# Decoder layer on one core: edge steps in other orders, small gate operations as two-tensor forms, last expert products in order

### What does this kernel compute?

```python
# self attention, thresholded
scores = einsum('btd,bsd->bts', x, x) / 16; probs = softmax(scores)
vac = where(probs < 0.01, probs, 0).sum(-1)          # one number per row
sparse = where(probs < 0.01, 0, probs); sparse /= sparse.sum(-1) + 1e-9
x = layernorm(x + sparse @ x + 0.01 * broadcast(vac) @ W.T)
# cross attention, 16 heads of 16
q, k, v = x @ Wq + bq, ctx @ Wk + bk, ctx @ Wv + bv
s = where(mask, -1e15, q @ k.T / 4)
x = layernorm(x + softmax(s) @ v @ Wo + bo)
# mixture of 8 experts, the best 2 by softmax(x @ Wr)
out = sum over the best 2 of p_e * (x @ Wi[e] @ Wo[e])
x = layernorm(x + out)
```

### What was edited?

The loop runs from step 3 to step 27 where it ran from 2 to 28, with its body as it was. The first three and the last four steps are written out anew for all five instruction streams. Some waits are dropped (`move_tail` on x2, `x1_bo` on x1, x1 on `x1_bo`) and others added (`mask`, the cast of the context, the two key casts, the stacking of the first keys). `gate_p` and `top_f` become operations of two tensors. The last tile's `m2` is put into a bank of its own, its products come in the order m0, m1, m2, m3, and five more idle products stand in its `lg`.

```diff
+LAST_MIX = (TILES - 1, "m2")
-FIRST_WHOLE, LAST_WHOLE = 2, BATCH - 4
+FIRST_WHOLE, LAST_WHOLE = 3, BATCH - 5
...
+        def mix_bank(t, name):
+            return psum[:, ST_BANKS[0], :] if (t, name) == LAST_MIX else bank_of[name]
...
 move_tail:
-                    sp.wait_ge(done["x2"], b + 1)
-                    settle(sp)
 stack_keys:
                 if n == 0:
                     sp.wait_ge(done["k_lo0"], b + 1)
                     settle(sp)
+                    sp.wait_ge(done["k_lo1"], b + 1)
+                    settle(sp)
...
 SP, the opening:
-            load_mask(2); load_mask(3); expert_weights(0); expert_weights(1); load_x(2); expert_weights(2)
-            low_queries_out(0); high_queries_out(0); expert_weights(3); expert_weights(4); stack_queries(0, 2)
+            load_x(2); expert_weights(0); expert_weights(1); expert_weights(2); expert_weights(3)
+            load_mask(2); expert_weights(4); high_queries_out(0); low_queries_out(0); stack_queries(0, 0)
...
 GpSimd:
 fill_ones:
                 if k == 0:
-                    pool.wait_ge(done["mask"], 2)
+                    pool.wait_ge(done["ctx_lo"], 2)
                 if k == 1:
-                    pool.wait_ge(done["rstd1"], 2)
-                if k == 2:
                     pool.wait_ge(done["rstd1"], 3)
 x1_bo:
-                pool.wait_ge(done["x1"], b + 1)
 mask:
+                if b >= 2:
+                    pool.wait_ge(max_ready, HEADS * (b - 1))
...
-            mask(0); var1(0); rstd1(0); low_context(0); mask(1); fill_ones(0); low_context(1); var1(1)
-            rstd1(1); fill_ones(1); low_context(2); var1(2); rstd1(2); fill_ones(2); x1_bo(0); x1_bo(1)
-            x1_bo(2); low_context(3); mask(2)
+            low_context(0); var1(0); rstd1(0); low_context(1); fill_ones(0); var1(1); rstd1(1); mask(0)
+            mask(1); low_context(2); var1(2); x1_bo(0); x1_bo(1); rstd1(2); fill_ones(1); fill_ones(2)
+            mask(2); low_context(3); var1(3); rstd1(3); var2(0); x1_bo(2); rstd2(0); x1_bo(3); mask(3)
+            low_context(4)
...
 ScalarE:
 k_hi0:
+                if b >= 1:
+                    act.wait_ge(k_stacked[(b - 1) % STACKS][1], turn(b - 1, 3, STACKS))
 k_hi1:
+                if b >= 1:
+                    act.wait_ge(k_stacked[(b - 1) % STACKS][0], turn(b - 1, 3, STACKS))
 high_context:
+                if b >= 2:
+                    act.wait_ge(done["V2"], b - 1)
...
 VectorE:
 normalize_x1:
-                if b >= 2:
-                    dve.wait_ge(done["x1_bo"], b - 1)
 gate_p:
-                nc.vector.tensor_scalar(gate_probs[:, :], gate_e[:, :], gate_recip[:, :], None, ALU.mult)\
+                nc.vector.tensor_tensor(gate_probs[:, :], gate_e[:, :], gate_recip[:, :].broadcast_to([ROWS, EXPERTS]),
+                                        ALU.mult)\
 top_f:
-                nc.vector.tensor_copy(top_float[:, :], top_index[:, :]).then_inc(done["top_f"], 1)
+                nc.vector.tensor_tensor(top_float[:, :], top_index[:, :], top_index[:, :], ALU.max).then_inc(done["top_f"], 1)
...
 VectorE, the end:
-            stats3(26); mom3(26); cross(27); gate_max(27); normalize_out(26); gate_r(27); gate_p(27)
-            top_p(27); top_i(27); top_f(27); gate_b(27); gate_a(27); gate(27); expert(27, 0); expert(27, 1)
+            stats3(26); cross(27); gate_max(27); mom3(26); gate_r(27); gate_p(27); top_p(27); top_i(27)
+            top_f(27); gate_a(27); gate_b(27); normalize_out(26); gate(27); expert(27, 0); expert(27, 1)
...
 TensorE:
 lg:
+                if t == TILES - 1:
+                    run_idle(5)
 mix_experts:
-                free(name, batch_of(t))
+                if (t, name) == LAST_MIX:
+                    pe.wait_ge(probs_ready, BLOCKS * BATCH)
+                else:
+                    free(name, batch_of(t))
...
-            Sc(0); open_blocks(); sum_attn_w(); PT(0); att(0); x1T_(0); Sc(1); qT(0); PT(1); expert_product(0)
-            expert_product(1); K0(0); sum_values_bias(); att(1); K1(0); V1(0); V0(0); expert_product(2)
+            Sc(0); open_blocks(); sum_attn_w(); PT(0); att(0); x1T_(0); Sc(1); qT(0); expert_product(0)
+            expert_product(1); PT(1); K0(0); sum_values_bias(); K1(0); V0(0); att(1); expert_product(2); V1(0)
...
-            m2(26); m3(26); x2T_(31); run_idle(5); lg(27); m3(27); m0(27); m1(27); m2(27)
+            weigh_values(31, 1); oT(31); m0(26); aT(31); m1(26); Wo(31); m2(26); m3(26); x2T_(31); run_idle(5); lg(27)
+            m0(27); m1(27); m2(27); m3(27)
```

More of the change, by code:

```diff
@@ L72 @@
          "q1", "q_hi0", "q_lo0", "q_hi1", "q_lo1", "K0", "k_hi0", "k_lo0", "K1",
[4 rows of a table removed]
-         "gate_p", "top_p", "top_i", "top_f", "gate_a", "gate_b", "gate", "m0", "m1",
-         "m2", "m3", "stats3", "mom3", "var3", "rstd3", "out")
[3 rows of a table added]
+         "x2T", "x2_hi", "x2_lo", "lg", "cross", "gate_max", "gate_exp", "gate_r", "gate_p",
+         "top_p", "top_i", "top_f", "gate_a", "gate_b", "gate", "m0", "m1", "m2",
+         "m3", "stats3", "mom3", "var3", "rstd3", "out")
 def turn(b, per, buffers):
@@ new lines, in _ @@
+            stack_keys(0, 1); stack_keys(0, 2); stack_keys(0, 3); load_x(3); stack_keys(1, 0)
+            stack_keys(1, 3); high_queries_out(1); neg_max_to_stack(0, 0); low_queries_out(1)
+            stack_keys(1, 2); stack_queries(1, 1); stack_queries(1, 0); stack_queries(1, 2); stack_keys(1, 1)
+            load_context(3); expert_weights(6); neg_max_to_stack(0, 1); load_x(4); high_queries_out(2)
+            low_queries_out(2); stack_keys(2, 0); stack_queries(2, 0); neg_max_to_stack(1, 0)
@@ new lines, in _ @@
+            stack_keys(2, 2); stack_queries(2, 2); stack_queries(2, 1); stack_keys(2, 1); stack_keys(2, 3)
+            neg_max_to_stack(1, 1); expert_weights(7); load_x(5); load_context(4); stack_keys(3, 0)
+            high_queries_out(3); load_mask(3); neg_max_to_stack(2, 0); low_queries_out(3); stack_keys(3, 2)
+            stack_queries(3, 0); stack_queries(3, 1); stack_queries(3, 2); stack_keys(3, 1); stack_keys(3, 3)
+            neg_max_to_stack(2, 1); move_tail(0); load_x(6); load_context(5); move_head(1)
@@ L609, in _ @@
                 at(it + 1, x1_bo)
[L610 to L613, removed]
+            var1(29); rstd1(29); var2(26); rstd2(26); var3(21); rstd3(21); var1(30); rstd1(30); mask(29)
+            low_context(30); var2(27); rstd2(27); x1_bo(29); mask(30); var3(22); rstd3(22); x1_bo(30)
+            low_context(31); var1(31); rstd1(31); mask(31); var2(28); rstd2(28); var3(23); rstd3(23)
+            x1_bo(31); var2(29); rstd2(29); var3(24); rstd3(24); var2(30); rstd2(30); var3(25); rstd3(25)
+            var2(31); rstd2(31); var3(26); rstd3(26); var3(27); rstd3(27)
         @block.scalar
@@ new lines, in _ @@
+            k_hi1(1); q0(1); q1(1); q_hi1(1); q_hi0(1); sparseT(2); nmaxT0(0); lay_mask(0, 0)
+            self_exponent(3); v2(0); high_context(2); high_expert(5); lay_mask(0, 1); v0(1); exponent(0, 0)
+            exponent(0, 1); lay_mask(0, 2); lay_mask(0, 3); v1(1); exponent(0, 2); exponent(0, 3); nmaxT1(0)
+            lay_mask(0, 4); lay_mask(0, 5); ax1T(2); exponent(0, 4); k_hi1(2); exponent(0, 5); lay_mask(0, 6)
+            q0(2); q1(2); q_hi0(2); q_hi1(2); k_hi0(2); exponent(0, 6); sparseT(3); lay_mask(0, 7)
@@ new lines, in _ @@
+            sparseT(30); x2_hi(26); exponent(27, 8); lay_mask(27, 10); nmaxT0(28); exponent(27, 9)
+            lay_mask(27, 11); exponent(27, 10); gate_exp(22); exponent(27, 11); lay_mask(28, 0)
+            lay_mask(28, 1); v2(28); o_sb(27); v0(29); self_exponent(31); exponent(28, 0); exponent(28, 1)
+            attnT(27); v1(29); high_context(30); lay_mask(28, 2); lay_mask(28, 3); nmaxT1(28); exponent(28, 2)
+            exponent(28, 3); lay_mask(28, 4); lay_mask(28, 5); k_hi0(30); ax1T(30); exponent(28, 4)
@@ new lines, in _ @@
+            exponent(28, 5); lay_mask(28, 6); q0(30); lay_mask(28, 7); q1(30); k_hi1(30); exponent(28, 6)
+            exponent(28, 7); lay_mask(28, 8); lay_mask(28, 9); q_hi0(30); sparseT(31); exponent(28, 8)
+            q_hi1(30); lay_mask(28, 10); x2_hi(27); nmaxT0(29); exponent(28, 9); lay_mask(28, 11)
+            exponent(28, 10); exponent(28, 11); v2(29); gate_exp(23); o_sb(28); high_context(31)
+            lay_mask(29, 0); v0(30); v1(30); lay_mask(29, 1); attnT(28); nmaxT1(29); exponent(29, 0)
@@ new lines, in _ @@
+            lay_mask(29, 2); exponent(29, 1); lay_mask(29, 3); exponent(29, 2); lay_mask(29, 4)
+            exponent(29, 3); lay_mask(29, 5); ax1T(31); exponent(29, 4); k_hi0(31); exponent(29, 5)
+            lay_mask(29, 6); k_hi1(31); lay_mask(29, 7); q0(31); exponent(29, 6); q1(31); lay_mask(29, 8)
+            q_hi1(31); q_hi0(31); exponent(29, 7); x2_hi(28); exponent(29, 8); lay_mask(29, 9)
+            lay_mask(29, 10); nmaxT0(30); exponent(29, 9); exponent(29, 10); lay_mask(29, 11); v2(30)
@@ new lines, in _ @@
```

(106 more changed lines are left out.)

180 lines of the change are left out of this document (55 added, 125 removed), and 7 rows, old and new, of the table STEPS.

### What did one profiled run look like?

One profiled execution on the slowest core, in us unless ns is written; L12 is line 12 of the kernel. 1 busy time (PEld: TensorE's weight loads), 2 busy tenths in 40 slices (PEclk: granted clock), 3 DMA queues, 4 the chain that ended last, 5 costly groups with the idle time before them and its releaser, 6 DMA issues. The chain is left out here.

```text
span 782.6 us, 22204 instructions
## 1 busy us (share of the span) xinstructions
PE 737.4 (94%) x7245; PEld 659.0 (84%) x7245; DVE 689.1 (88%) x2608; ACT 592.5 (76%) x1435; POOL 199.6 (25%) x288
## 2 busy tenths in 40 slices
PE   5879899999999999999999999999999999999995
PEld 4768788888889888888898888889888888899874
DVE  5676789999999989999999989999999989998996
ACT  2347897878888798788887888888878798878740
POOL 4141122332321232323212332231223332312201
PEclk8899999999999999999999999999999999999999
DMA  8665555555545565546455555555565556534300
GB/s 231 174 178 149 155 156 144 142 152 138 158 133 137 150 163 149 155 129 156 131 142 150 147 159 149 146 131 142 146 154 143 147 148 165 159 100 125 87 21 26
DMA packets 75666, 110.90 MB, mean 142 GB/s; under 512 B 14224, under 2 KB 59168, under 8 KB 75552
## 3 DMA queue, kind: packets, MB, share of 16 engines
q1 hardware_dynamic: 75552, 109.49, 52.4%
HBM read 50.23 MB, written 18.35 MB: 88 GB/s over the span
## 5 line engine op out<-in xcount | busy, mean ns | idle before, releaser
L943 DVE CUSTOM_DVE_ANT_0 scores_left<-psum,mask_add 112x375 f32<-112x375 f32 x512 | 271.3, 543 | 31.5 <-PE psum L1398 20.9
L641 ACT ACTIVATE probsT<-psum 125x448 f32<-125x448 f32 x384 | 201.9, 536 | 13.9 <-PE psum L1416 10.6
L1398 PE MATMUL psum<-k_stack,q_stack 96*112 96x376 f32 x512 | 185.9, 367 | 16.5 <-DVE nmax L943 14.4
L626 ACT ACTIVATE psum<-mask_u 125x448 f32<-125x448 uint8 x372 | 198.4, 540 | 3.7
L1416 PE MATMUL psum<-q_stack,k_stack 97*125 97x224 f32 x768 | 150.0, 280 | 0.1
L1416 PEld LDWEIGHTS psum<-q_stack,k_stack 97*125 97x125 f32 x768 | 137.1, 189 | 10.8 <-DVE psum L1035 1.1
L1182 DVE SCALAR_TENSOR_TENSOR late<-psum,gate,late 128x256 f32<-128x256 f32 x224 | 107.5, 480 | 12.4 <-PE psum L1619 7.4
L1398 PEld LDWEIGHTS psum<-k_stack,q_stack 96*112 96x112 f32 x512 | 90.5, 178 | 32.9 <-DVE nmax L943 22.0
L1619 PE MATMUL psum<-we_hi,x_hi 128*128 128x512 f32 x224 | 91.0, 406 | 0.8 <-DVE late L1182 0.8
L587 POOL TENSOR_TENSOR ctx_lo<-ctx_sb,ctx_hi 128x752 fp32r<-128x752 f32 x32 | 57.5, 1797 | 133.3 <-ACT ctx_hi L743 133.2
L1619 PE MATMUL psum<-we_hi,x_lo 128*128 128x512 f32 x224 | 88.8, 396 | 0.0
(11 more groups left out here) (169 smaller groups left out, 1651.1 us busy)
## 6 DMA issues: line engine op xcount, KB each, us to landing
k_stack<-k_hi SPq DMA_DIRECT2D x256, 94.0 KB, 2.5
q_stack<-q_scratch SPq DMA_DIRECT2D x96, 224.0 KB, 3.9
ctx_sb<-in_context_T SPq DMA_DIRECT2D x32, 376.0 KB, 3.7
k_stack<-k_lo SPq DMA_DIRECT2D x128, 94.0 KB, 2.5
q_scratch<-q_lo SPq DMA_DIRECT2D x32, 224.0 KB, 1.9
q_scratch<-q_hi SPq DMA_DIRECT2D x32, 224.0 KB, 2.1
xT<-in_x_T SPq DMA_DIRECT2D x32, 112.0 KB, 2.4
x_sb<-in_x SPq DMA_DIRECT2D x32, 112.0 KB, 3.1
```

The source lines that it names most:

```text
L626: nc.scalar.activation(psum[0:KP, ST_BANKS[i % 2], 0:4 * TOK].rearrange("p (h q) -> p h q", h=4), mask_u8[b % MASKS][:, KEYS + t * TOK:KEY ...
L641: nc.scalar.activation(probsT[:, place, i % KT, :], psum[0:KP, ST_BANKS[i % 2], 0:4 * TOK], ACT.Exp, scale=-1.0).then_inc(probs_ready, 1)
L943: nc.vector.tensor_tensor_reduce(scores_left[:, n % 2, :], psum[0:TOK, S_BANKS[n % 2], 0:KEYS], mask_add[b % 2][:, :], 1.0, 3.0e38, ALU.ad ...
L1398: nc.tensor.matmul(psum[0:TOK, S_BANKS[n % 2], 0:KEYS_EVEN], q_stack[s][0:96, pair, odd, c, :], k_stack[s][0:96, pair, c, :], start=True, ...
```

### What were the times without the change?

| | before |
|---|---|
| median of 3 runs | 779.55 us (777.74 to 780.37) |
| profiled execution | 784.41 us, its span 782.6 us |
| TensorE products busy | 737.4 us, 94% |
| VectorE busy | 689.1 us, 88% |
| ScalarE busy | 592.5 us, 76% |
| GpSimd busy | 199.6 us, 25% |
| mean granted TensorE clock | 0.981 |

### Did it help?

Run time went down by 1.0%.

The changed kernel takes 772.61 us (median of 5 runs, 771.36 to 773.11), the one before 780.37 us beside it (777.74 to 781.92). The ratio is 0.9898, with a 95% interval from 0.9881 to 0.9915: faster by 7.8 us, inside the range given, but more than twice the 3 us that were forecast.

What follows compares the result with a forecast made beforehand. The prediction took TensorE as the limit mid-kernel, with the room in the opening: 779.55 - 3 (opening) - 0.5 (gate_p) + 0.6 (end) = 776.65 us, stated as 776.5 us, range 771.5 to 781.5 us.

Steps and rivals of the forecast that it cites:

- TensorE is the limit of the loop, so the loop gains almost nothing.: Middle of the kernel: TensorE busy 97.08 us of 100, VectorE 92.71; only small things remain, the room being in the opening.
- Of 7.7 us in which TensorE idles between 40 and 60 us and between 80 and 90 us, 3 us come back.: Opening: TensorE idles 2.64 + 3.12 us and 1.97 us there; the new orders were estimated to recover 3 us.
- The mechanism named for the opening: Opening: low part of context 0 before GpSimd's mask, x 2 loaded before masks, three steps interleaved more evenly; 3 us together.
- The waits added to masks and casts cost nothing.: Loop: waits added to mask, context cast and key casts should have their conditions met long before; no cost counted.
- 0.5 us from gate_p as an operation of two tensors.: Each tile's gate chain: perhaps 0.06 us of 0.23 us saved, 28 times; about 0.5 us of 1.7 us may show.
- The end: 0.6 us gained by the bank of the last m2, 1.2 us lost by five more idle products.: Last tile: VectorE's 0.58 us idle goes, but the gate chain starts about 1.2 us later; net loss 0.6 us.
- A slower kernel at 782.5 us, if the hand-written orders fit each other badly.: Seven edge steps: fixed orders meet worse than the loop's, with held key stacks and delayed gate; 782.5 us, slower 0.18.

### Why was the prediction right in direction and less than half the size?

The main cause of the 7.8 us: the opening, where each engine works through its queue in order, was arranged so that fewer late instructions stood in front of ready ones. With all five new opening orders and everything else as before, the kernel took 771.09 us beside 780.56 us, 9.5 us less.

- **TensorE is the limit of the loop, so the loop gains almost nothing.** Right. From the first head of batch 3 to that of batch 28 the traces show 560.3 us before and 560.6 us after.
- **Of 7.7 us in which TensorE idles between 40 and 60 us and between 80 and 90 us, 3 us come back.** This is the step that failed, by a factor of three: the new openings alone gained 9.5 us. The forecast left out the first 40 us. There TensorE idled 4.92 us in one piece until 15.76 us and ran at a mean clock of 0.63 and 0.69 between 10 and 30 us, and the first head started at 41.7 us; it now starts at 35.4 us. The rest was too small as well: between the first head and batch 3 the traces gained another 6.8 us. The two sum to 13.1 us, more than the 9.5 us of the medians, since the profiled execution of the kernel before lay 4 us above its median. The idle time of one engine also understated the loss, as slow products at half clock count as busy.
- **The mechanism named for the opening: the context ahead of the mask on GpSimd, x of batch 2 ahead of the masks in the transfers, steps more evenly interleaved.** Right, but how GpSimd's order matters was not seen. Two normalisations of x1 on VectorE, 0.41 us alone, took 1.85 us and 2.78 us while GpSimd's context work and a memset ran beside them, and a third waited 2.94 us for a sum that stood behind another memset in GpSimd's queue. GpSimd's new order alone took 3.9 us off (776.68 us beside 780.56 us), and its old order put back into the changed kernel added 3.4 us. That the held and late normalisations are the reason is read in the traces and not tested by itself. It is not simply their sum either: the held time of the first two is 1.44 + 2.37 = 3.8 us, but in the changed kernel the third is held in their place, for 2.77 us.
- **Where the rest of the opening's gain is.** With GpSimd's new order, the passage from batch 0 to batch 1 was put in order on TensorE, ScalarE and VectorE at once: this gave 2.2 us more (774.82 us beside 780.9 us). Swaps at the same place on TensorE and VectorE, without ScalarE's and without the earlier cast of an expert's product, and with one more swap earlier in the opening, cost 2.0 to 3.4 us by the ratios. The last 3.4 us were not isolated. The transfers' order belongs to them: with the old one under four new queues the kernel took 778.84 us in the median, and in one execution of it, of 785.59 us, TensorE waited 2.3 us for an expert's weights and 2.0 us for an x.
- **The waits added to masks and casts cost nothing.** Right as far as shown: the loop holds these waits in its steps and takes 560.6 us for 560.3 us. No run takes them out by themselves.
- **0.5 us from gate_p as an operation of two tensors.** This failed too: the loop gained nothing. The forecast took the 0.23 us of the last tile, and there the saving came as forecast, 0.17 us for 0.23 us. But over 28 tiles gate_p had a median of 1.348 us before and 1.342 us after, because in the loop it starts while GpSimd's 1.8 us of context work runs (at 117.71 us before, beside an instruction from 117.23 to 119.03 us). The Trainium skill, page "SBUF — State Buffer", section "Who interferes with whom", says that an instruction of VectorE with two inputs in SBUF contends with one of GpSimd that reads SBUF; the trace agrees for the new form, at 1.342 us.
- **The end: 0.6 us gained by the bank of the last m2, 1.2 us lost by five more idle products.** Both terms were sized right in the traces, and a third was missed. The last eight accumulations took 4.60 us instead of 5.08 us. With five idle products instead of ten, it was 13.2 us instead of 14.3 us from the last tile's second cast (x_lo) to the end, though the median moved by only 0.1 us (772.47 us), inside the noise. But 1.1 us more was lost ahead of this cast, in the changed kernel with five and with ten idle products alike (103.6 us from batch 28's first head, for 102.5 us), so the end lost 1.4 us where 0.6 us was forecast. Which of the end's new orders costs it is open; both of these traces have 3.4 us at the lower clock there, from 745.2 us, and the kernel before has none there.
- **A slower kernel at 782.5 us, if the hand-written orders fit each other badly.** It did not come, though its mechanism is real: with three swaps on two engines the kernel took 783.62 us beside 780.93 us.

The single executions bound the clock's own share. At the same mean clock of 0.992 one execution of the kernel before took 779.94 us, and three of the changed kernel, in another group of runs, 771.36 us, 771.94 us and 773.11 us: 6.8 to 8.6 us are there without any difference in the mean clock. Within one group of executions of the kernel before, the time rose from 779.94 us at 0.992 to 782.57 us at 0.983, with a median near 0.986; by an estimate from these the better clock of the changed kernel is worth under 2 us. Eight useless products in TensorE's first idle stretch raised the clock of 10 to 30 us a little (to 0.71 and 0.77) and did not shorten the time (781.68 us beside 780.56 us). Why the clock is lower in one execution than in the next is open.

### What carries over to other kernels?

Ahead of an estimate for an opening, follow the chain from time zero to the first useful instruction of the busiest engine, and look there for instructions that take longer than their own median: they show waits that no idle time shows. Change one engine's order together with those that feed it and wait for it: moving late instructions out of the way in two queues moved the wait to a cast and to a mask and cost 2.0 to 3.4 us, while the same place in order on three engines gained 2.2 us. For an operation that is repeated, take the price from its median over all uses, not from the last one. Where the granted clock differs between two kernels, compare executions at the same mean clock before the clock is called the cause.

### Not expected of the hardware

- A VectorE instruction can last nearly seven times as long beside GpSimd: 2.78 us for 0.41 us, and it ends within 0.2 us of GpSimd's instruction. A memset of GpSimd on one partition (2.6 us) does this as well as work on 128 partitions.
- Written as an operation of two tensors, the gate's 8-column product was held just as long (1.342 us for 1.348 us). Where GpSimd left it alone, it was shorter: 0.13 us for 0.22 us at the shortest:

```profile
L1136 DVE TENSOR_SCALAR gate_p<-gate_exp,gate_r x28: 216/1348/1370, 117.7 to 770.9; 128x8 f32<-128x8 f32 x28
```
```profile
L1163 DVE TENSOR_TENSOR gate_p<-gate_exp,gate_r x28: 134/1342/1366, 105.1 to 759.9; 128x8 f32<-128x8 f32 x28
```

- TensorE's clock fell to its lower level (1.2 GHz, granted 0.5) at 12.6 us in the kernel before, within the first idle stretch of 4.9 us, and stayed there for 13.65 us, in which TensorE was busy for more than 9 us. In the changed kernel it fell at 14.7 us, 1.1 us behind a stretch of 3.25 us, and stayed there for 3.41 us; in two other kernels with the same opening it was 6.83 us. The Trainium skill, page "TensorE: Matmul & The Clock Gate", section "What's actually happening", says that the clock has only two levels; the trace agrees, with 0.5 and 1.0 as the only grants in it.
